# LoRA products of a group's four tiles moved to four partition blocks

### What does this kernel compute?

```python
def _L1_cond_ref(x, adapter_mapping, W, b, lora_As, lora_Bs):
    R = 16
    SCALING = 32 / R
    base_out = jnp.einsum('bti,oi->bto', x, W) + b
    A = lora_As[adapter_mapping]
    Bm = lora_Bs[adapter_mapping]
    lora_h = jnp.einsum('bti,bir->btr', x, A)
    lora_out = jnp.einsum('btr,bro->bto', lora_h, Bm)
    return base_out + lora_out * SCALING
...
H_res = sinkhorn_log(H_res_logits)      # 50 iterations, from rms-normalised base_out
```

### What was edited?

The product of tile t of a group writes PSUM partitions 32t to 32t+15, in columns 0 to 127 of the bank, instead of partitions 0 to 15 in columns 128t on; the loop over tiles is now inside the loop over chunks. ScalarE copies each tile's block with an activation of its own, four per group in place of one. The output weights and the bias row of tile t move to the partitions that start at 32t, which makes four bias transfers of one. The hidden values' tile goes from 32x1024 to 128x256 elements, `lora1_b` from 128x4096 to 128x1024, and `above`, used much later, gets memory of its own.

```diff
-        lora1_b = sb("lora1_b", [P, B, F])
+        lora1_b = sb("lora1_b", [P, G, F])
-        lora1_h = sb("lora1_h", [32, N])
+        lora1_h = sb("lora1_h", [P, G, P])
-        above = lora1_b[:].rearrange("p b f -> p (b f)").bitcast(BF16).rearrange("p (u h j w) -> p u h j w", u=2, h=2, j=C)
+        above = sb("above", [P, 2, 2, C, W], BF16)
...
-                sp.dma_start(lora1_b[0:R, b, :], a["lora1_b"][bass.ds(slot, 1)].rearrange("a r f -> r (a f)")).then_inc(lora_in, 16)
+                sp.dma_start(lora1_b[32 * (b % T):32 * (b % T) + R, b // T, :], a["lora1_b"][bass.ds(slot, 1)].rearrange("a r f -> r (a f)")).then_inc(lora_in, 16)
...
-            pool.dma_start(lora1_b[R:R + 1, :, :], a["b1"].rearrange("(a b n) -> a b n", a=1, b=1).broadcast_to([1, B, F])).then_inc(b1_in, 16)
+            for t in range(T):
+                pool.dma_start(lora1_b[32 * t + R:32 * t + R + 1, :, :],
+                               a["b1"].rearrange("(a b n) -> a b n", a=1, b=1).broadcast_to([1, G, F])).then_inc(b1_in, 16)
...
                 pe.wait_ge(upd_done[0], (g + 1) * C)
-                for t in range(T):
-                    b = g * T + t
-                    last = product(bank[2 + g][0:R, t * P:(t + 1) * P],
-                                   [(lora1_a[:, b, c * R:(c + 1) * R], X[:, c, tile_of(g, t)]) for c in range(C)])
+                for c in range(C):
+                    for t in range(T):
+                        last = pe.matmul(bank[2 + g][32 * t:32 * t + R, 0:P], lora1_a[:, g * T + t, c * R:(c + 1) * R], X[:, c, tile_of(g, t)],
+                                         start=(c == 0), stop=(c == C - 1))
                 last.then_inc(lora1_mm, 1)
...
-            pe.wait_ge(b1_in, 16)
+            pe.wait_ge(b1_in, 16 * T)
...
-                pe.wait_ge(lora1_done, b // T + 1)
-                pe.matmul(bank[4 + b % 2][:], lora1_h[0:R + 1, b * P:(b + 1) * P], lora1_b[0:R + 1, b, :], start=False, stop=True).then_inc(c1_mm, 1)
+                pe.wait_ge(lora1_done, b + 1)
+                rows = slice(32 * (b % T), 32 * (b % T) + R + 1)
+                pe.matmul(bank[4 + b % 2][:], lora1_h[rows, b // T, :], lora1_b[rows, b // T, :], start=False, stop=True).then_inc(c1_mm, 1)
...
                 act.wait_ge(lora1_mm, g + 1)
-                act.activation(lora1_h[0:R, toks[g]], bank[2 + g][0:R, :], ACT.Copy, scale=L1_SCALE).then_inc(lora1_done, 1)
+                for t in range(T):
+                    rows = slice(32 * t, 32 * t + R)
+                    act.activation(lora1_h[rows, g, :], bank[2 + g][rows, 0:P], ACT.Copy, scale=L1_SCALE).then_inc(lora1_done, 1)
```

### What does the profiler show before the change?

The page is one execution under the profiler, slowest core; times in us unless marked ns, Lnnn a source line. Parts: engine busy times, 40 slices in busy tenths (PEclk is TensorE's granted clock), DMA queues, the critical chain, the costliest instruction groups (busy, mean ns, idle before and its releaser), DMA issues. The chain is left out here.

```text
span 332.5 us, 4430 instructions
## 1 busy us (share of the span) xinstructions
PE 289.0 (87%) x1328; PEld 164.9 (50%) x1328; DVE 258.5 (78%) x1070; ACT 115.6 (35%) x265; POOL 51.1 (15%) x88
## 2 busy tenths in 40 slices
PE   1784899989998999999879998696959999987995
PEld 1341554535456657554974743345627444453452
DVE  1037800398888999999999889999999799688656
ACT  1020023206322581622900100005579465555500
POOL 8100000000000000000000000006347534490000
PEclk9998799857996999999999999799878999999899
DMA  4921940000000000000000000000000000273006
GB/s 170 281 83 34 400 166 0 0 0 3 1 0 0 3 0 1 2 1 0 1 2 0 0 3 1 0 0 0 0 3 0 1 0 0 75 221 87 3 0 252
DMA packets 7976, 14.91 MB, mean 45 GB/s; under 512 B 3096, under 2 KB 3240, under 8 KB 7568
## 3 DMA queue, kind: packets, MB, share of 16 engines
q1 hardware_dynamic: 6432, 11.84, 10.2%
q0 software_dynamic: 1232, 2.78, 3.3%
q10 hardware_dynamic: 288, 0.01, 0.0%
HBM read 9.38 MB, written 2.10 MB: 35 GB/s over the span
## 5 line engine op out<-in xcount | busy, mean ns | idle before, releaser
L1082 DVE RECIPROCAL sk_r<-sk_s 128x16 f32<-128x16 f32 x196 | 42.3, 239 | 2.4
L1078 DVE TENSOR_REDUCE sk_s<-Pm 128x16 f32<-128x64 f32 x196 | 42.0, 237 | 2.4
L1086 DVE TENSOR_TENSOR Pm<-Pm,sk_r 128x64 f32<-128x64 f32 x196 | 38.8, 220 | 2.4
L357 POOL TENSOR_SCALAR w_base<-c,d_inv 128x512 f32<-128x512 f32 x4 | 3.1, 768 | 213.9 <-DVE c L1173 213.9
L573 PE MATMUL bank<-X,fold_base 128*128 128x512 f32 x64 | 30.6, 623 | 3.7 <-DVE lg L1158 3.7
L374 PE MATMUL bank<-w_ffn,w_base 128*128 128x512 f32 (+1 forms) x96 | 31.4, 486 | 0.0
L437 PE MATMUL bank<-w,X 128*128 128x512 f32 x64 | 30.5, 604 | 0.0
L544 PE MATMUL bank<-fold_base,X 128*128 128x512 f32 x64 | 28.4, 592 | 0.0
L1105 DVE SCALAR_TENSOR_TENSOR mixed<-c,H,mixed 128x128 f32<-128x128 f32 x96 | 26.3, 341 | 0.0
L374 PEld LDWEIGHTS bank<-w_ffn,w_base 128*128 128x128 f32 x96 | 15.9, 191 | 15.3 <-issue 15.3
L573 PEld LDWEIGHTS bank<-X,fold_base 128*128 128x128 f32 x64 | 12.7, 199 | 20.5 <-issue 15.9
(11 more groups left out here) (215 smaller groups left out, 501.5 us busy)
## 6 DMA issues: line engine op xcount, KB each, us to landing
w_ffn<-in_w_ffn SPq DMA_DIRECT2D x1, 2304.0 KB, 11.8
X<-in_x SPq DMA_DIRECT2D x2, 1024.0 KB, 10.9
out_x<-c SPq DMA_DIRECT2D x8, 256.0 KB, 2.1
w<-in_w POOLq DMA_DIRECT2D x1, 1024.0 KB, 7.9
w_base<-in_w_base SPq DMA_DIRECT2D x1, 1024.0 KB, 5.1
mixed<-w_base SPq DMA_DIRECT2D x16, 64.0 KB, 2.7
mixed<-w_base POOLq DMA_DIRECT2D x16, 64.0 KB, 2.4
w_gate<-in_w_gate SPq DMA_DIRECT2D x2, 272.0 KB, 10.4
```

The lines of the kernel that those rows point to most:

```text
L357: pool.tensor_scalar(level[v], X3[:, n % C, toks[n // C]], d_inv[:, v:v + 1], ROUND, ALU.mult, ALU.add).then_inc(pool_scaled, 1)
L1078: dve.tensor_reduce(sk_s[:, g], src, X_AXIS, ALU.add).then_inc(sk_step[g], 1)
L1082: dve.reciprocal(sk_r[:, g], sk_s[:, g]).then_inc(sk_step[g], 1)
L1086: dve.tensor_tensor(Pm[:, g], Pm[:, g], sk_r[:, g].unsqueeze(2 if by_col else 3).broadcast_to([P, T, NS, NS]), ALU.mult).then_inc(sk_step[ ...
```

### How long did it take before?

| what | value |
|---|---|
| time, median of 3 | 333.94 us |
| the profiled execution's own time | 334.21 us |
| its span | 332.5 us |
| TensorE matmul busy (PE) | 289.0 us, 87% |
| VectorE busy (DVE) | 258.5 us, 78% |
| ScalarE busy (ACT) | 115.6 us, 35% |
| GpSimd busy (POOL) | 51.1 us, 15% |
| mean granted TensorE clock | 0.933 of full speed |

### What happened to the run time?

New time over old: 0.9898, so faster.

| | before | after |
|---|---|---|
| time, median of 9 | 333.94 us (332.07 to 335.69) | 330.66 us (329.29 to 332.43) |
| ratio after / before, 95% interval | | 0.9898 (0.9865 to 0.9932) |
| the profiled execution's own time | 334.21 us | 329.31 us |
| its span | 332.5 us | 327.6 us |
| mean granted TensorE clock | 0.933 | 0.932 |

The account below looks back on a forecast made before the run. It took TensorE to bound the first group and VectorE what follows. Products 2.4 us, less 0.4 for the clock, plus 0.4 for the second group's wait, gave 2.4 us: 333.94 - 2.4 = 331.5 us, range 329.9 to 332.9.

Parts of the forecast that it names:

- one wait: At the second group's normalisation: VectorE's wait of 0.37 us goes, entered in the sum as 0.4 us.
- What bounds the stage: Where the change acts: TensorE bounds the first group, VectorE what follows; VectorE idles 21.45 us for the fourth tile's output.
- The rate of the records: First group's 32 LoRA records: at 65 to 100 ns they take 2.1 to 3.2 us, middle 2.6, saving 2.4 us.
- The clock's share: First large products after the LoRA products: they would begin at the low clock level, taking 0.4 us off the saving.
- The four small ScalarE copies hidden: On ScalarE: four small copies hide behind the first tile's four chunk products; not in the sum.
- The second group hidden: Second group's LoRA products: VectorE is nearly dense, so their saving is mostly hidden; only a 0.37 us wait goes.
- The move as neutral: Three further bias transfers come early on GpSimd's queue; not in the sum, no size given.
- The strongest rival, no overlap and 335.5 us,: LoRA products: different blocks do not overlap, each block change adds 50 ns, 1.6 us over 32; slower had chance 0.06.

### Why was the prediction right, with one step missing?

The main cause of the gain is that the LoRA products of four tiles run at once. With these products alone in four blocks and in turn, all else as before, the kernel took 332.25 us, ratio 0.9929 (0.9898 to 0.996), or 2.4 us less (1.3 to 3.4). The whole change measured 330.66 us against 333.94, ratio 0.9898 (0.9865 to 0.9932), or 3.4 us less. A further part comes from where the weights and the bias land, which alone gave 1.4 us (0.2 to 2.5). The intervals of the two overlap, so that the products are the larger part rests on the traces: from the first LoRA product to the normalisation the whole change took off 2.17 us and the products alone 1.63 (29.11 to 27.48 us), while the move brought the start forward by 1.3 us in the mean.

- **Direction and size.** I forecast 331.5 us (329.9 to 332.9), 2.4 us less. The time lies in the range. The 2.4 us was all meant to come from the products and one wait. That the kernel with the products alone also gave 2.4 us is in part luck, since two terms of the sum were off in opposite ways and the measured gain has an interval of 2 us.
- **What bounds the stage: right.** Before, VectorE idled 21.45 us until TensorE had the fourth tile's output; now 17.97. From there to the end of the span it is 269.06 us before and 268.82 after, so the gain arrives almost whole. In the traces of the six experiments it is 268.2 to 269.7.
- **The rate of the records: right mechanism, too careful.** I took 65 to 100 ns a record, by analogy to later products in four blocks (65 ns). The 32 records took 1.91 us, 60 ns each, and that at a clock of 0.50. The first group went from 5.05 to 1.91 us, 3.1 us less where the sum had 2.4.
- **The clock's share: right mechanism, too small.** I took off 0.4 us for large products that now meet the low clock. The eight records of the first tile's large product went from 3.70 to 4.67 us, 1.0 us. The two sizes err against each other: net 3.1 - 1.0 = 2.1 to 2.2 us in the traces, 2.0 in the sum. From the first LoRA product to the normalisation it is 29.11 us before and 26.94 after, 2.17 less.
- **The four small ScalarE copies hidden: right.** TensorE stands idle nowhere between the LoRA products and the product that reads the copied values, which starts at 38.27 us.
- **The second group hidden: right.** With the blocks in turn in the first group only and tile by tile in the second, the kernel took 329.65 us, no worse than the whole change. With them in turn in the second group only it took 332.17 us, no better than with tile by tile in both (330.88). From the first normalisation to the second it is 39.19 us with the second group tile by tile and 39.20 with it in turn. The wait of 0.37 us at the second normalisation went, as forecast, but a wait for the logits in the first group grew from 0.17 to 0.44 us. Before, the time between the normalisations was 39.41 us, so the 0.4 us in the sum came to 0.1 to 0.2.
- **The move as neutral: wrong.** Of the move I named the three further bias transfers, as early ones, and left it all out of the sum. With the move alone, the products as before, the kernel took 333.5 us, ratio 0.9959 (0.9926 to 0.9993), 1.4 us less. In five traces with the move the products start at 31.84 to 32.97 us, in three without it at 33.21 to 34.33; the means lie 1.3 us apart, as do those of the last LoRA weight transfer's issue (30.21 and 31.51 us). I had read the wait for the LoRA weights as fixed. It ends the idle time before the products, so anything that speeds the chain of transfers is on the path.
- **The strongest rival, no overlap and 335.5 us,** needed records that cost more in turn; its 50 ns for each change of block was an assumption with no row behind it. The records took 60 ns each, against 158 before in the first group.

What stays open is which piece of the move speeds the transfers. Cutting the bias transfer in four at its old partition did not show it: 333.6 us, ratio 0.9974 (0.9939 to 1.001), start at 33.65 us.

### What carries over to other kernels?

Small-rank products with full contraction (here 128 rows, 16 columns) go to different blocks of 32 output partitions, with neighbours in different blocks: 32 records fell from 5.05 us to 1.91. The blocks matter first. With each tile in its own block but the tiles one after another the records took 3.60 us and the kernel 330.88 us, which can't be told from the 330.66 us with neighbours in different blocks. Look for the group of them that another engine waits for; the same edit in the second group was worth nothing. When a change also moves where weights land, and the trace shows the engine waiting for just these transfers, put the transfers in the sum too, and run the two halves apart, since single traces differed by 1.5 us over the stretch where the clock rose earlier in one.

### What was not expected of the hardware?

- Tile by tile, with each tile in its own block, gives overlap as well: 13 and 14 records under way in a microsecond at clock 0.50 against 6 before, and 24 with blocks in turn. A group's 32 records take 4.39 us at this clock.
- At clock 0.50 the records with blocks in turn still took 60 ns each (1.91 us for 32, in both groups). Four blocks at the low clock were faster than one block at the high one: 24 records under way in a microsecond against 12.
- Two kernels with the same program through the first group differed by 29.22 - 27.67 = 1.55 us over it, with the clock back at 1.00 about 2.5 us later in one.
- Where the weights and the bias land went with a shift in the issue of the last of sixteen transfers by 1.3 us (30.21 against 31.51 us, means of five and three traces), though the sizes and the order of these sixteen were the same.
